# Four outer rows split ahead, a wider first frame normalised, cores moved to the second step, the last store in two

### What does this kernel compute?

```python
r = sigmoid(ir + hr); z = sigmoid(iz + hz)      # ir, iz, i_n: xi @ wih.T;  hr, hz, h_n: h @ whh.T
n = tanh(i_n + r * h_n)
ctx = (1 - z) * n + z * h
h_new = tanh(conv1d(ctx, cw) + cb)              # 3 taps along the line
...
out = x + einsum(concat(ctx_down, ctx_up, ctx_left), w_comb) + b_comb
```

### Which lines change?

Nine pieces in place of six are split in the opening: all four outer rows first, then the two outer columns, then both columns and the first row of the second ring. `edges` takes eight rows in place of four, `strip` four columns in place of two, and `core` becomes smaller. The cores leave the opening and go to blocks (1, 1), (1, 2) and (2, 0). Later pieces are split one block later than before for rings from the third on, TensorE's input_products(1, 1) go ahead of hidden_products(0, 1), and the last store becomes two of half the size.

```diff
@@ -71,16 +71,16 @@
 RINGS = H // 4
 FIRST_ROWS = [Cells((row, row + 1), (0, W)) for row in (0, H - 1, 1, H - 2)]
 FIRST_COLS = [Cells((2, H - 2), (col, col + 1)) for col in (W - 1, W - 2)]
-AHEAD_PIECES = FIRST_ROWS[0:3] + FIRST_COLS[0:1] + FIRST_ROWS[3:] + FIRST_COLS[1:]
+SECOND_RING = ring_pieces(1)
+AHEAD_PIECES = FIRST_ROWS + FIRST_COLS + SECOND_RING[0:3]
 
 
 def pieces_of_blocks():
 
-    first = ring_pieces(1)
-    found = {(1, 1): first[0:2], (1, 2): first[2:4], (2, 0): first[4:5], (2, 1): first[5:6]}
+    found = {(1, 1): SECOND_RING[3:4], (1, 2): SECOND_RING[4:5], (2, 0): SECOND_RING[5:6]}
     for i in range(2, RINGS):
         for n, cells in enumerate(ring_pieces(i)):
-            found.setdefault(divmod(DIRS * (2 * i - 2) + n, DIRS), []).append(cells)
+            found.setdefault(divmod(2 * DIRS * i - 5 + n, DIRS), []).append(cells)
     return found
 
 
@@ -96,7 +96,9 @@
 POOL_UNITS = ("in 0", "rec 0", "conv 0", "in 1")
 DVE_UNITS = ("conv 1", "rec 1", "in 2", "conv 2", "rec 2", "comb")
 UNITS = POOL_UNITS + DVE_UNITS
-COMB_BLOCK = UNROLLED - 1, 1
+COMB_BLOCK = UNROLLED - 1, 2
+CORE_ON_ACT = {(1, 1): (5,), (1, 2): (6,), (2, 0): (7,)}
+CORE_ON_DVE = {(1, 1): (0,), (1, 2): (1, 2), (2, 0): (3, 4)}
 
 
 def build(nc, x_d, w_d, bias_d, out_d):
@@ -290,13 +292,13 @@
 
 
         def edges(ap):
-            return ap.rearrange("p (g r) w -> p g (r w)", r=2)[:, 0:H // 2:H // 2 - 1, :]
+            return ap.rearrange("p (g r) w -> p g (r w)", r=4)[:, 0:H // 4:H // 4 - 1, :]
 
         def strip(ap):
-            return ap[:, 2:H - 2, W - 2:W]
+            return ap[:, 4:H - 4, W - 4:W]
 
         def core(ap):
-            return ap[:, 2:H - 2, 0:W - 2]
+            return ap[:, 4:H - 4, 0:W - 4]
 
         def piece(ap, part, cells):
 
@@ -341,12 +343,19 @@
                 load_weights(k)
             sp.dma_start(biases[:], bias_d).then_inc(bias_loaded, 16)
 
-            for n in range(CHUNKS // STORE_CHUNKS):
+            whole = CHUNKS // STORE_CHUNKS - 1
+            for n in range(whole):
                 sp.wait_ge(y_summed, STORE_CHUNKS * (n + 1))
                 sp.dma_start(out_d[:, :, n * STORE_ROWS:(n + 1) * STORE_ROWS, :]
                              .rearrange("b c h w -> c b (h w)"), y_sb[:, n, :, :]) \
                     .then_inc(y_stored, 16)
-            sp.wait_ge(y_stored, 16 * (CHUNKS // STORE_CHUNKS))
+            for part in range(STORE_CHUNKS):
+                c = STORE_CHUNKS * whole + part
+                sp.wait_ge(y_summed, c + 1)
+                sp.dma_start(out_d[:, :, c * CHUNK_ROWS:(c + 1) * CHUNK_ROWS, :].rearrange("b c h w -> c b (h w)"),
+                             y_sb[:, whole, :, part * CHUNK_ROWS * W:(part + 1) * CHUNK_ROWS * W]) \
+                    .then_inc(y_stored, 16)
+            sp.wait_ge(y_stored, 16 * (whole + STORE_CHUNKS))
 
         @block.gpsimd
         def _(pool):
@@ -456,7 +465,7 @@
                 magnitude_sums(k)
             for b in ACT_NORMED:
                 normalise(b, edges)
-            for cells in AHEAD_PIECES[0:3]:
+            for cells in FIRST_ROWS:
                 x_hi(cells, 1)
 
             act.wait_ge(bias_loaded, 16)
@@ -498,8 +507,10 @@
             def steps(t, j):
                 now, nxt, before = lagged(t, j, 0), lagged(t, j, -1), lagged(t, j, 1)
                 if isinstance(t, int):
+                    for b in CORE_ON_ACT.get((t, j), ()):
+                        normalise(b, core)
                     for cells in SPLIT_IN_BLOCK.get((t, j), ()):
-                        x_hi(cells, 3)
+                        x_hi(cells, 2 if (t, j) <= max(CORE_ON_ACT) else 3)
                     if (t, j) == COMB_BLOCK:
                         weights_hi(UNITS.index("comb"))
                 if exists(now[1]):
@@ -523,28 +534,27 @@
                 for b in ACT_NORMED[0:2]:
                     normalise(b, strip)
                 context_hi(1, 0)
-                normalise(ACT_NORMED[2], strip)
                 hidden(0, 0)
                 hidden_hi(0, 0)
+                normalise(ACT_NORMED[2], strip)
                 x_hi(FIRST_COLS[0], 2)
                 weights_hi(UNITS.index("in 2"))
                 hidden(1, 0)
                 hidden_hi(1, 0)
                 gates(0, 1)
-                x_hi(FIRST_ROWS[3], 2)
                 x_hi(FIRST_COLS[1], 2)
                 gates(2, 0)
                 new_value(2, 0)
+                new_value(0, 1)
                 weights_hi(UNITS.index("conv 2"))
-                new_value(0, 1)
                 context_hi(2, 0)
-                normalise(ACT_NORMED[0], core)
                 gates(1, 1)
+                x_hi(SECOND_RING[0], 2)
                 context_hi(0, 1)
-                for b in ACT_NORMED[1:]:
-                    normalise(b, core)
+                x_hi(SECOND_RING[1], 2)
                 hidden(2, 0)
                 hidden_hi(2, 0)
+                x_hi(SECOND_RING[2], 2)
                 weights_hi(UNITS.index("rec 2"))
 
             opening()
@@ -663,10 +673,11 @@
             for b in dve_normed:
                 normalise(b, edges)
             normalise(dve_normed[0], strip)
-            x_lo(AHEAD_PIECES[0])
-            x_lo(AHEAD_PIECES[1])
+            for cells in FIRST_ROWS[0:2]:
+                x_lo(cells)
             weight_scales(1)
-            x_lo(AHEAD_PIECES[2])
+            for cells in FIRST_ROWS[2:]:
+                x_lo(cells)
 
             def lines(ap):
                 return ap.rearrange("p (l b) -> p l b", b=B)
@@ -727,6 +738,8 @@
                 if isinstance(t, int):
                     for cells in SPLIT_IN_BLOCK.get((t, j), ()):
                         x_lo(cells)
+                    for b in CORE_ON_DVE.get((t, j), ()):
+                        normalise(b, core)
                     if (t, j) == COMB_BLOCK:
                         weights_lo(UNITS.index("comb"))
                 if exists(nxt[1]):
@@ -757,22 +770,19 @@
                 reset_hidden(0, 1)
                 tanh_argument(0, 1)
                 z_times_h(0)
-                x_lo(FIRST_ROWS[3])
                 x_lo(FIRST_COLS[1])
-                for b in dve_normed[0:2]:
-                    normalise(b, core)
                 blend(2, 0)
                 weights_lo(UNITS.index("conv 2"))
                 context_lo(2, 0)
                 blend(0, 1)
-                normalise(dve_normed[2], core)
+                x_lo(SECOND_RING[0])
                 reset_hidden(1, 1)
                 context_lo(0, 1)
                 tanh_argument(1, 1)
-                for b in dve_normed[3:]:
-                    normalise(b, core)
+                x_lo(SECOND_RING[1])
                 hidden_lo(2, 0)
                 z_times_h(1)
+                x_lo(SECOND_RING[2])
                 weights_lo(UNITS.index("rec 2"))
 
             dve.wait_ge(sides_zero, DIRS)
@@ -982,9 +992,9 @@
                 unit_ready("conv 1")
                 convolution(1, 0)
                 unit_ready("rec 0")
+                input_products(1, 1)
                 hidden_products(0, 1)
                 input_products(2, 0)
-                input_products(1, 1)
                 unit_ready("rec 1")
                 hidden_products(1, 1)
                 unit_ready("conv 2")
```

### Where does the old version spend its time?

How to read it: one execution, slowest core, us unless ns; L and a number is a source line. 1 busy time by engine, 2 the same in 40 slices (tenths; PEclk the granted TensorE clock), 3 DMA queues, 4 the chain that set the end, 5 groups by cost and what they waited for, 6 DMA issues and landing times.

```text
span 350.7 us, 7730 instructions
## 1 busy us (share of the span) xinstructions
PE 325.7 (93%) x2725; PEld 263.0 (75%) x2725; DVE 294.3 (84%) x781; ACT 252.3 (72%) x587; POOL 11.0 (3%) x24
## 2 busy tenths in 40 slices
PE   0596869999999999999999999999999999999994
PEld 0254648888888888888888888888888888874442
DVE  1868849999999999999998998998989898996332
ACT  4967938888888878787777777777777777767500
POOL 2630000000000000000000000000000000000000
PEclk9999889999999999999999999999999999999999
DMA  7900000000000000000000000000000000001654
GB/s 299 401 3 2 2 0 2 2 0 3 3 0 2 1 2 2 1 2 3 0 0 0 0 0 0 0 0 0 0 0 0 0 0 0 0 2 30 173 153 125
DMA packets 10211, 10.61 MB, mean 30 GB/s; under 512 B 464, under 2 KB 8784, under 8 KB 10192
## 3 DMA queue, kind: packets, MB, share of 16 engines
q1 hardware_dynamic: 10192, 10.36, 8.7%
HBM read 6.16 MB, written 4.19 MB: 30 GB/s over the span
## 4 chain that ended last, share of the span: by engine, by line
PE 87%; ACT 4%; DVE 4%; DMA 3%; SPq 1%; issue 1%; ACTq 0%; DVEq 0%
PE rz_bank L839 23%; PE conv_bank L839 17%; PE rz_bank L842 11%; PE n_bank L839 11%; PE conv_bank L842 8%; PE n_bank L842 6%; DMA x<-x_dram 3%; PE rz_bank L948 2%; PE n_bank L952 1%; PE n_bank L950 1%; PE rz_bank L952 1%; PE rz_bank L950 1%; PE n_bank L948 1%; PE rz_bank L813 1%; ACT rz L467 1%; DVE stats L574 1%
## 5 line engine op out<-in xcount | busy, mean ns | idle before, releaser
L839 PE MATMUL conv_bank<-ctx_store,w_parts 128*128 (+1 forms) x558 | 107.8, 274 | 1.9 <-ACT hval L484 1.0
L839 PE MATMUL rz_bank<-x_rows,w_parts 128*128 128x256 f16 (+1 forms) x384 | 79.0, 273 | 5.7 <-DVE x_rows L616 4.2
L839 PE MATMUL rz_bank<-h_parts,w_parts 128*128 128x256 f16 x372 | 77.4, 276 | 0.6 <-DVE w_parts L624 0.5
L479 ACT ACTIVATE nval<-npre 128x256 f32<-128x256 f32 x93 | 38.7, 416 | 51.7 <-DVE npre L707 51.5
L467 ACT ACTIVATE rz<-rz_bank,descale 128x512 f32<-128x512 f32 x96 | 65.9, 687 | 12.2 <-PE rz_bank L839 4.6
L842 PE MATMUL conv_bank<-ctx_store,w_parts 128*128 (+1 forms) x279 | 66.5, 274 | 0.0
L839 PEld LDWEIGHTS conv_bank<-ctx_store,w_parts 128*128 128x128 f16 x558 | 54.5, 98 | 15.4 <-issue 2.6
L695 DVE SCALAR_TENSOR_TENSOR npre<-n_bank,descale,rz 128x256 f32<-128x256 f32 x93 | 45.0, 484 | 20.7 <-ACT rz L467 19.5
L484 ACT ACTIVATE hval<-conv_bank,biases,descale 128x256 f32<-128x256 f32 x93 | 51.3, 552 | 4.6 <-PE conv_bank L839 4.6
L842 PE MATMUL rz_bank<-x_rows,w_parts 128*128 128x256 f16 (+1 forms) x192 | 52.3, 273 | 0.0
L839 PE MATMUL n_bank<-x_rows,w_parts 128*128 128x256 f16 (+1 forms) x192 | 47.6, 275 | 0.0
(11 more groups left out here) (90 smaller groups left out, 410.0 us busy)
## 6 DMA issues: line engine op xcount, KB each, us to landing
x<-x_dram SPq DMA_DIRECT2D x8, 512.0 KB, 8.4
out_dram<-x_rows SPq DMA_DIRECT2D x8, 512.0 KB, 3.2
ctx_store<-weights_dram SPq DMA_DIRECT2D x3, 576.0 KB, 5.0
ctx_store<-weights_dram SPq DMA_DIRECT2D x1, 192.0 KB, 12.1
biases<-biases_dram SPq DMA_DIRECT2D x1, 2.0 KB, 11.7
```

The costliest lines, as they stand in the source:

```text
L479: nc.scalar.activation(nval[k][:], npre[k][:], ACT.Tanh).then_inc(n_done[k], 1)
L839: last = nc.tensor.matmul(out, w_block(HI, k, n), parts(hi_or_lo), start=start, stop=stop and hi_or_lo == LO, skip_group_check=True)
```

### What were the times without the change?

| | before |
|---|---|
| median of 3 runs | 352.17 us |
| profiled execution | 352.39 us |
| its span | 350.7 us |
| TensorE (PE) busy | 325.7 us, 93% |
| VectorE (DVE) busy | 294.3 us, 84% |
| ScalarE (ACT) busy | 252.3 us, 72% |
| TensorE's share of the chain that ended last | 87% |

### Faster or slower?

Change in run time: -1.6%.

The changed kernel takes 346.37 us (346.06 to 346.73, four runs) against 352.16 us (351.92 to 352.49, four runs): a ratio of 0.9835, interval 0.9818 to 0.9852, or 5.8 us less. 4.9 us had been forecast, and the time lies in the range.

What follows compares the result with a forecast made beforehand. TensorE was taken to bound the kernel from 52 us to the last store, the gain lying in the opening before. 6.7 us of waits less what is given back, net 4.5, plus 0.4 for the store: 352.2 - 4.5 - 0.4 = 347.3 us, range 344.9 to 350.0.

Steps and rivals of the forecast that it cites:

- the waits for pieces of x: Opening: TensorE's waits of 4.2 us (3.5 behind row 2, 0.7 earlier) and 1.5 us for row 30's x_hi should go.
- the 1 us more: Ahead of the first hidden values: about 1 us of ScalarE's cores saved, within the 6.7 us of waits to go.
- What is given back: Costs set against 6.7 us: wider edges 0.4, input_products(1, 1) moved 0.8, cores in three blocks 1 us; net gain 4.5 us.
- Cores in three blocks: Blocks need VectorE some 3.6, 4.2, 4.2 us, 3 us over TensorE's pace; 1 us estimated beyond the idle time filled.
- The wider edges: Ahead of step 0, in the opening: about 0.4 us given back.
- input_products(1, 1) ahead of hidden_products(0, 1): TensorE's order in the opening: about 0.8 us given back.
- the cores' place delays the pieces: Opening: eight core normalisations ahead of the pieces delay them, 0.67 us each on VectorE, 1.14 us each on ScalarE.
- The early fourth row: Opening: the 1.5 us wait for row 30's x_hi should go; input_products(1, 1) moved ahead gives back about 0.8 us.
- The last store: Tail: 285 GB/s for about 1.8 us after the last sum; half of it should end 0.4 us sooner, packets half as long.
- The way to the other side: Three blocks: overloaded VectorE stalls TensorE in each, clock falls to half for several blocks, 353.5 us; slower given 0.05.

### Why the forecast of the total was right and its parts were not

The main cause of the gain is that the first pieces of the second ring are split before TensorE comes to their lines. With those pieces alone put back into the blocks the kernel took 351.3 us in place of 346.4 (4.3 to 5.3 us more by the ratios to the kernel before), and from the start of normalising to the last sum it needed 325.27 us, as long as the kernel before the change (325.32 us) and 5.60 us longer than the changed kernel (319.67 us). TensorE waited 4.7 us for row 2 again, its granted clock fell to 0.50 and 0.65 behind the wait, and VectorE ran dry for 4.74 us. What the single parts were worth, told below, adds up to more than the 5.8 us gained: the parts overlap and cannot be summed.

That the total came out within 1 us of the forecast is partly luck: less of TensorE's waiting went than the sum had, and a term that it did not have, the clock, worked the same way.

- **That the waits for pieces of x go (5.7 us by the forecast).** Right: neither the 4.2 us for low parts nor the 1.5 us for the high part of row 30 is left. Of the 1 us more that moving ScalarE's cores was to save ahead of the first hidden values, about 0.6 us came: TensorE's wait for them went from 1.0 to 0.4 us. But these 6.7 us less waiting, minus 2.2 us given back, were to be the gain of 4.5 us, and TensorE's idle time from the start of normalising to the last sum fell by only 2.27 us, from 9.44 to 7.17.
- **The step that failed: the sum counted waits and left TensorE's clock out.** Before the change the granted clock was 0.55 in 34.6 to 38.2 us and 0.61 in 47.75 to 52.1 us, each time behind waits for pieces; after it, it stays at 1.00. The same 2692 matmuls are busy 312.50 us in place of 315.88. In these two executions the 3.38 us are more than the waits gave, and the forecast read the 0.61 only as a place where VectorE had time. That the clock lies on the path was shown in the kernel before: with fourteen idle products in its longest pause the wait ended no sooner, the clock behind it stayed at 1.00, and the kernel gained 1.3 us (0.8 to 1.9). How much more of the 3.38 us counted stays open: executions of the kernel before at a mean granted clock of 0.995 took 351.9 and 352.0 us, at 0.987 352.4 to 352.6 us, far less apart than the 2.8 us of clock between them. The Trainium skill, "TensorE: Matmul & The Clock Gate", Part 1, says that the throttled state is the default and activity releases it, with levels of 1.2 and 2.4 GHz; the granted 0.50 behind the waits is that lower level, and the traces agree in that it comes with waits and goes again while TensorE works.
- **What is given back was mis-sized in one term, and one was missing.** Cores in three blocks: 1 us forecast, waits of 0.29, 0.83 and 0.84 us measured, 2.0 us. The wider edges (0.4 us forecast) moved the first product from 2.16 to 2.53 us behind x_shift, where normalising begins: 0.37 us, as forecast. input_products(1, 1) ahead of hidden_products(0, 1) (0.8 us forecast): the latter starts 9.54 us behind x_shift in place of 8.43, so 1.11 - 0.37 = 0.74 us, as forecast. Not in the sum at all was 1.5 us for the low weights of the third direction's convolution: TensorE now comes to it before VectorE has made them.
- **That the cores' place delays the pieces.** Half right. With the cores put back into the opening, and the pieces still ahead there, the kernel took 347.3 us, about 1 us more and not clear of noise, and TensorE waited no longer in all (6.75 against 7.17 us); it waited in two longer pauses, and the clock lay at 0.50 for 6 us. By the code, the early pieces need the wider frame, not the cores' move. In the trace the move cuts the waiting into shorter pieces, and the clock stays up; that this is why the move pays is not shown.
- **The early fourth row** (row 30 split ahead of the outer columns, and input_products(1, 1), which need it, earlier on TensorE) was worth more than the 1.5 + 0.7 us of waits less the 0.8 us given back: with that order undone the kernel took 348.6 us, 2.2 us more; in the trace 0.67 us of it is idle time and 1.67 us busy time at a lower clock.
- **The last store (0.4 us).** Sent in two halves, it brought 0.75 us against the same kernel with one store, on one chip. The forecast sized the loss from shorter pieces too high: the second half's bytes moved at 221 GB/s in a full microsecond, the whole store's at 285, so that half the bytes still end well sooner. The Trainium skill, "DMA: Bandwidth & Descriptors", Specifications, names 512 B as the smallest transfer for full rate; the pieces of the half store are 256 B (two rows of 32 f32), and the trace agrees in that they are slower.
- **The way to the other side, TensorE stalled in the three blocks until its clock falls,** came by half: it stalls in each, up to 0.84 us, and the clock stays at 1.00.

### What carries over to other kernels?

When a busy engine stands behind short waits, add up its busy time over the same instructions before and after as well as its idle time: in two pairs of traces 2.63 of 5.60 us and 1.67 of 2.34 us lay in slower products behind a wait, not in the wait. Such an account tells where the time lies, not what it would save: of 3.4 us found so in the kernel before, filling the longest pause won 1.3 us. Work that is needed in a later stage can go either before or into that stage; what has to be early is the small piece for which the next stage's first product waits. And where total waiting could not be shortened, in one pair of traces several short waits came out 1.2 us cheaper than two long ones, a difference that the times do not show clear of noise.

### What did the runs show that was not expected?

A wait need not be long for the clock to fall. In the kernel before the change, 0.55 followed waits of 1.48 and 0.70 us with four products between them:

```profile
32.78 0.27 PE L839 MATMUL rz_bank<-x_rows,w_parts 128*128 128x256 f16 x1 [1.48 <-ACT x_rows L444]
...
34.08 0.39 PE L839 MATMUL rz_bank<-x_rows,w_parts 128*128 128x256 f16 x2 [0.70 <-DVE x_rows L616]
```

A wait of 1.50 us in the changed kernel, with more products on both sides, was followed by 1.00. In a kernel with the cores back in the opening, 0.50 for 6 us followed a wait of 2.58 us, and a second wait of 1.72 us fell into it. What tells these cases apart, no run here shows. Nor does one kernel always lose the same: over 26 executions of the kernel before, on two chips, the mean granted clock went from 0.982 to 0.995.

With fourteen products that compute nothing a kernel became 1.3 us faster, though the wait that they filled ended no sooner: the first product behind it started 26.32 us behind x_shift, 26.02 without them.
